# Routed feed-forwards of a four-layer decoder: the shared experts' chunks first, the router's steps in pieces beside them, the weights spread by DMA

**Trace summary.** The page is one execution under the profiler, slowest core; times in us unless marked ns, Lnnn a source line. Parts: engine busy times, 40 slices in busy tenths (PEclk is TensorE's granted clock), DMA queues, the critical chain, the costliest instruction groups (busy, mean ns, idle before and its releaser), DMA issues. The chain is left out here.

```text
span 3144.3 us, 48214 instructions
## 1 busy us (share of the span) xinstructions
PE 2904.8 (92%) x17993; PEld 1699.2 (54%) x17997; DVE 1877.9 (60%) x3657; ACT 1242.5 (40%) x1997; POOL 1230.3 (39%) x1127
## 2 busy tenths in 40 slices
PE   4899999969999889899999989989899999587999
PEld 3655655545455463355556567653355556345444
DVE  5548888842222257798895143347788885654222
ACT  3446666611111142466663122222466663523221
POOL 4228888700334024466664000004466664211000
PEclk8889999989999989999999999999999999888999
DMA  1136566514122112255563010012255553001111
GB/s 33 45 102 150 142 149 143 126 30 132 40 102 87 65 40 76 55 133 137 134 145 102 11 48 21 26 44 80 55 137 135 146 129 79 16 12 24 41 40 34
DMA packets 203011, 255.17 MB, mean 81 GB/s; under 512 B 121034, under 2 KB 142908, under 8 KB 200332
## 3 DMA queue, kind: packets, MB, share of 16 engines
q1 hardware_dynamic: 202204, 250.91, 30.7%
q10 hardware_dynamic: 576, 1.18, 0.1%
HBM read 120.52 MB, written 21.38 MB: 45 GB/s over the span
## 5 line engine op out<-in xcount | busy, mean ns | idle before, releaser
L1802 ACT ACTIVATE l2x_shared<-l2x_shared,l2x_a_low 128x1500 f32<-128x1500 f32 x112 | 173.3, 1547 | 149.8 <-DVE l2x_shared L1754 149.8
L1802 ACT ACTIVATE l1x_shared<-l1x_shared,l1x_a_low 128x1500 f32<-128x1500 f32 x112 | 173.3, 1547 | 149.5 <-DVE l1x_shared L1754 149.5
L1802 ACT ACTIVATE l0x_shared<-l0x_shared,l0x_a_low 128x1500 f32<-128x1500 f32 x112 | 173.3, 1547 | 138.5 <-DVE l0x_shared L1754 137.2
L1353 POOL TENSOR_TENSOR l2x_q_straight<-l2x_q_straight,l2x_q_crossed 128x448 f32<-128x448 f32 x48 | 54.6, 1137 | 340.3 <-DVE l2x_q_crossed L1344 340.3
L2046 DVE TENSOR_TENSOR l0f_times_up<-l0f_gate,l0f_U 128x448 f32<-128x448 f32 x64 | 39.8, 621 | 237.0 <-PE l0f_U L1964 237.0
L1666 PE MATMUL l2x_a_S_ps<-l2x_kt,l2x_a_q 64*128 64x366 f32 (+1 forms) x896 | 173.3, 502 | 1.0 <-DVE l2x_shared L1754 0.7
L1666 PE MATMUL l1x_a_S_ps<-l1x_kt,l1x_a_q 64*128 64x366 f32 (+1 forms) x896 | 173.4, 503 | 0.6 <-DVE l1x_shared L1754 0.6
L1666 PE MATMUL l0x_a_S_ps<-l0x_kt,l0x_a_q 64*128 64x366 f32 (+1 forms) x896 | 172.5, 502 | 0.6 <-DVE l0x_shared L1754 0.5
L1602 POOL COPY l1x_space<-normed 32x1024 f32<-32x1024 f32 x128 | 132.6, 1036 | 90.6 <-DVE normed L1770 83.6
L1602 POOL COPY l2x_space<-normed 32x1024 f32<-32x1024 f32 x128 | 132.6, 1036 | 88.5 <-DVE normed L1770 81.6
L2015 ACT ACTIVATE l0f_gate<-l0f_G 128x448 f32<-128x448 f32 x72 | 39.2, 544 | 310.8 <-PE l0f_G L1959 310.8
(11 more groups left out here) (678 smaller groups left out, 6718.1 us busy)
## 6 DMA issues: line engine op xcount, KB each, us to landing
l0x_space<-normed SPq DMA_DIRECT2D x128, 128.0 KB
l1x_space<-normed SPq DMA_DIRECT2D x128, 128.0 KB, 2.3
l2x_space<-normed SPq DMA_DIRECT2D x128, 128.0 KB, 2.3
l0x_space<-l0x_a_blocks SPq DMA_DIRECT2D x124, 96.0 KB, 3.6
l1x_space<-l1x_a_blocks SPq DMA_DIRECT2D x124, 96.0 KB, 3.2
l2x_space<-l2x_a_blocks SPq DMA_DIRECT2D x124, 96.0 KB, 3.0
l0f_gu<-in_L_ffn_gu SPq DMA_DIRECT2D x36, 256.0 KB, 2.6
l0x_a_q<-l0x_qa SPq DMA_DIRECT2D x32, 224.0 KB
```

What stands on the lines that cost most here:

```text
L1353: pool.tensor_tensor(straight[:, n % 2, k], straight[:, n % 2, k], crossed[:, k], ALU.add).then_inc(rotated, 1)
L1802: act.activation(p[:, n % 2], p[:, n % 2], ACT.Exp, bias=low[:, n % 2, 1:2], scale=-1.0, accum_out=den[:, b % 2, k:k + 1]).then_inc(exp_re ...
```

**Old kernel.**

| what | value |
|---|---|
| median of the 3 runs | 3149.91 us (3147.82 to 3156.69) |
| the profiled execution | 3146.17 us, span 3144.3 us |
| mean granted clock of TensorE over the span | 0.959 of full speed |
| busy: PE, PEld, DVE, ACT, POOL | 92%, 54%, 60%, 40%, 39% of the span |
| L0's router and feed-forward | from 672.5 us of the span, first G at 703.3 us, last chunk's out until about 1070 us |
| L3's router and feed-forward | from 2877.6 us, first G at 2894.3 us, until the end |

**Computes.**

```python
def _L0_ffn_ref(...):                       # 64 experts of 64 units, 2 shared of 256
    xm = x.mean(axis=1)
    h1 = gelu(xm @ te_W1.T + te_b1)
    task_dist = softmax(h1 @ te_W2.T + te_b2)
    dom = task_dist @ affinity.T
    logits = x @ Wr.T + 0.5 * dom[:, None, :]
    scores = softmax(logits)
    topk_idx = top_k(logits + router_bias, 4)
    topk_scores = scores[topk_idx]
    combine[topk_idx] = topk_scores / (topk_scores.sum() + 1e-08)
    hw = silu(x @ Wg) * (x @ Wu) * combine
    return hw @ Wd + sum((silu(x @ Sg[i]) * (x @ Su[i])) @ Sd[i])

def _L3_ffn_ref(...):                       # 16 experts of 176 units, one shared of 176
    scores = sigmoid(x @ gate_w.T) + gate_b
    weights, indices = top_k(scores, 4)
    weights = weights / weights.sum()
    routed = (silu((x @ w1_routed) * (x @ w3_routed)) * weights) @ w2_routed
    return routed + (silu(x @ w1_shared) * (x @ w3_shared)) @ w2_shared
```

**Change tried.**

- The shared chunks come first (4 in L0, 2 in L3), then the routed ones. The routers' own stages go; their steps are put between the steps of the shared chunks, by tables of positions: `products` for PE, `scalar` for ACT, `vector` for DVE. The router's PSUM is C and Y, its scratch in L0 the space that `Early` loads later.
- C, `stacked`, `pick`, the three bf16 parts and the index tables go. The weights are chosen with MAX and MATCH_REPLACE, turned in 32 bits, copied to SBUF (`kept`), stored to DRAM by a DMA, and for each routed chunk two DMAs spread the rows of its experts over the partitions that hold their units (`spread_to`, two buffers of 128 x 896). DVE multiplies by that buffer instead of C.
- The logits of L0 are made directly per token block, 3 products for each of 8 blocks, not turned and turned back. The domain shares are multiplied by the table `own` first.

```diff
         with Work(nc) as block:
             @block.sync
             def _(sp):
                 if fetch is not None:
+                    if router:
+                        router.fetch(sp)
                     for n in range(3, N):
+                        if router and n == router.SPREAD_AT:
+                            router.spread(sp)
                         sp.wait_ge(down_done, 2 * (n - 3) + 2)
                         for dst, source in fetch(n):
                             sp.dma_start(dst, source).then_inc(arrived[n % 3], 16)
+                        if router and n >= router.FIRST + 3:
+                            router.share(sp, n - 1)
                         if early:
                             early.moves(sp, n)
+                if router:
+                    sp.wait_ge(down_done, 2 * (N - 3) + 2)
+                    router.share(sp, N - 1)
                 if ending:
                     ending.fetch(sp)
                 if early:
...
-                    if where is not None:
-                        blk, j = where
-                        if k > 0:
-                            pe.wait_ge(hidden, k)
-                        pe.matmul(C[0:hid, 0:V], pick[:, j, 0:hid], stacked[:, blk, g * V:(g + 1) * V], start=True,
-                                  stop=True).then_inc(factor_ready, 1)
...
+                if router:
+                    router.begins(pe)
                 for n in range(N):
                     if fetch is not None and n > 2:
                         pe.wait_ge(arrived[n % 3], 32 * (n // 3))
                     first(n, 0)
+                    if router:
+                        router.products(pe, 4 * n)
                     if n > 0:
                         second(n - 1, 1)
+                    if router:
+                        router.products(pe, 4 * n + 1)
                     first(n, 1)
+                    if router:
+                        router.products(pe, 4 * n + 2)
...
+                        if router:
+                            router.scalar(act, k)
...
-                        if where is None:
+                        if not routed:
...
+                            if router:
+                                router.vector(dve, k)
                             continue
...
-                        dve.wait_ge(factor_ready, factored[n] * 2 + g + 1)
+                        dve.wait_ge(router.shared[n % 2], 32 * ((n - router.FIRST) // 2 + 1))
                         if n > 0:
                             dve.wait_ge(down_done, k - 1)
-                        dve.tensor_tensor(hw[0:hid, g], (a if product_first else h)[0:hid, g], C[0:hid, 0:V],
-                                          ALU.mult).then_inc(hidden, 1)
+                        dve.tensor_tensor(hw[0:hid, g], (a if product_first else h)[0:hid, g],
+                                          router.spread_to[0:hid, n % 2, g * V:(g + 1) * V], ALU.mult).then_inc(hidden, 1)
+                        router.vector(dve, k)
...
+class Choice:
...
+    def largest(self, dve, link):
+        for t in range(NT):
+            last = dve.max(self.top[:, t, :], self.vals[:, t, :])
+        link(last)
+        link(dve.memset(self.top[:, :, 4:8], -FAR))
+    def chosen(self, dve, link):
+        for t in range(NT):
+            last = dve.match_replace(self.left[:, t, :], self.top[:, t, :], self.vals[:, t, :], FAR)
+        link(last)
+    def turn_weights(self, pe, weights):
+        pe.wait_ge(self.weighed, 1)
+        for t in range(NT):
+            bank = (self.C, self.Y)[t // 4]
+            last = pe.transpose(bank[0:self.e, t % 4 * 128:(t % 4 + 1) * 128], weights[:, t, :], self.m.ident[:])
+        last.then_inc(self.weights_turned, 1)
+    def keep_weights(self, copy, eng, half):
+        eng.wait_ge(self.weights_turned, 1)
+        copy(compact(self.kept[:, half * HALF * S:(half + 1) * HALF * S]),
+             slots((self.C, self.Y)[half][0:self.e, :])).then_inc(self.weights_kept, 1)
+    def spread(self, sp):
+        sp.wait_ge(self.weights_kept, 2)
+        sp.dma_start(self.dram, self.kept[:]).then_inc(self.stored, 16)
+        sp.wait_ge(self.stored, 16)
+        for n in range(self.FIRST, self.FIRST + 2):
+            self.share(sp, n)
+    def share(self, sp, n):
+        for lane, expert in self.owners(n):
+            sp.dma_start(self.spread_to[lane, n % 2, :],
+                         self.dram[expert].partition_broadcast(lane.stop - lane.start)).then_inc(self.shared[n % 2], 16)
...
+class DomainRouter(Choice):
...
+    FIRST, SPREAD_AT = 4, 6
...
+    def owners(self, n):
+        k = 2 * (n - self.FIRST)
+        return [(slice(0, 64), k), (slice(64, 128), k + 1)]
...
+    def products(self, pe, at):
+        m, C, Y, ND = self.m, self.C, self.Y, self.ND
+        if at == 0:
+            pe.wait_ge(self.mean_ready, 1)
+            for c in range(DC):
+                last = pe.matmul(C[:, 0:B], self.te1[:, c, :], self.xm[:, c, :], start=(c == 0), stop=(c == DC - 1))
+            last.then_inc(self.h1_ready, 1)
+        if at == 2:
+            pe.wait_ge(self.gelu_ready, 1)
+            pe.matmul(C[0:B, 64:64 + ND], self.h1[:], self.te2[:], start=True, stop=False)
...
+        if at == 5:
+            pe.wait_ge(self.td_done, 1)
...
+                last = pe.matmul(bank[0:ND, :], self.td[:], self.own[:, g * 512:(g + 1) * 512], start=True, stop=True)
+            last.then_inc(self.shares_ready, 1)
+        if at == 6:
+            pe.wait_ge(self.shares_kept, 2)
+            for t in range(NT):
+                token = slice(t * 128, (t + 1) * 128)
+                pe.matmul(self.lg[:, t, :], self.shares[:, token], self.aff[:], start=True, stop=False)
                 for c in range(DC):
+                    last = pe.matmul(self.lg[:, t, :], m.ht[:, c, token], self.wr[:, c, :], start=False, stop=(c == DC - 1))
+            last.then_inc(self.logits_ready, 1)
+        if at == 12:
+            self.turn_weights(pe, self.scores)
+        if at == 20:
+            pe.wait_ge(self.weights_kept, 2)
+    def scalar(self, act, k):
+        if k == 0:
+            act.wait_ge(self.h1_ready, 1)
+            act.activation(self.h1[:], self.C[:, 0:B], ACT.Gelu, bias=self.b1[:]).then_inc(self.gelu_ready, 1)
+            load_table(act, self.m, ACT.Silu, 1)
+        if k == 1:
+            act.wait_ge(self.td_shifted, 1)
+            act.activation(self.td[:], self.td[:], ACT.Exp).then_inc(self.td_exp, 1)
+            load_table(act, self.m, ACT.Silu, 2)
+        if k == 2:
+            act.wait_ge(self.shares_ready, 1)
+            act.copy(self.shares[:, 0:512], self.C[0:self.ND, :]).then_inc(self.shares_kept, 1)
+        if k == 4:
+            act.wait_ge(self.squashed, 1)
+            act.activation(self.scores, self.scores, ACT.Exp).then_inc(self.squashed, 1)
+            load_table(act, self.m, ACT.Silu, 3)
+        if k == 6:
+            self.keep_weights(act.copy, act, 0)
+    def vector(self, dve, k):
+        link, e = self.link, self.E
+        if k == 1:
+            dve.wait_ge(self.td_ready, 1)
...
+            dve.wait_ge(self.td_exp, 1)
...
+        if k == 2:
+            dve.wait_ge(self.shares_ready, 1)
+            dve.tensor_copy(self.shares[:, 512:1024], self.Y[0:self.ND, :]).then_inc(self.shares_kept, 1)
+        if k == 3:
+            dve.wait_ge(self.logits_ready, 1)
...
+            self.largest(dve, link)
+        if k == 4:
+            self.chosen(dve, link)
+        if k == 5:
+            dve.wait_ge(self.squashed, 2)
+            link(dve.tensor_reduce(self.all[:], self.scores, AX.X, ALU.add))
...
+            dve.tensor_tensor(self.scores, self.scores, each_token(self.one, e), ALU.mult).then_inc(self.weighed, 1)
+        if k == 6:
+            self.keep_weights(dve.tensor_copy, dve, 1)
...
 def l0_ffn(nc, m, d):
...
+        router = DomainRouter(st, m, d)
+        SHARED = router.FIRST
 
         def fetch(n):
-            return [(gu[:, n % 3], d["L0_ffn_gu"][n]), (wd[:, n % 3], d["L0_ffn_down"][n])]
+            k = n - SHARED if n >= SHARED else n + 32
+            return [(gu[:, n % 3], d["L0_ffn_gu"][k]), (wd[:, n % 3], d["L0_ffn_down"][k])]
...
-        yield from l0_router(nc, m, d, stacked, pick, [part for n in range(3) for part in fetch(n)])
+        yield Head("l0f_ln", router.loads + [part for n in range(3) for part in fetch(n)])
         early = Early(nc, st, m, d)
-        gated_ffn(nc, m, "l0f_", [(128, (n // 16, n % 16), False) for n in range(32)] + [(128, None, False)] * 4,
-                  weight, fetch, stacked, pick, early)
+        gated_ffn(nc, m, "l0f_", [(128, False, False)] * SHARED + [(128, True, False)] * 32,
+                  weight, fetch, router, early)
...
+class SigmoidRouter(Choice):
...
+    FIRST, SPREAD_AT = 2, 3
...
+    def owners(self, n):
+        k, unit = divmod(128 * (n - self.FIRST), self.UNITS)
+        here = min(128, self.UNITS - unit)
+        if here == 128:
```

(56 more changed lines are left out.)

348 lines of the change are left out of this document (114 added, 234 removed).

**Forecast.** PE's own time was taken as the bound in both stages; -27.6 us in L0 and -30.1 in L3 sum to -57.7, taking the median from 3149.91 to 3092 us, range 3082 to 3108, chance 0.84.

**After the run.** Change in run time: -1.7%.

The changed kernel takes 3099.44 us (median of 4 runs, 3097.97 to 3101.56), against 3149.58 us before; the ratio is 0.983 (95% interval 0.9813 to 0.9848). That is 50.1 us less where 57.7 were forecast; the time lies in the stated range, 7.4 us over the stated value. The profiled execution took 3097.97 us (span 3096.1 us), 48.2 us of span less than before.

A forecast was written before the change was run, and what follows sets the result against it.

The forecast's parts named there:

- C's price: Slot of the bf16 product C in each routed half, counted whole on PE: 12.2 us saved in L0, 21.6 in L3.
- The routers' pieces beside the loops: Router steps on DVE and ACT, table loads included, run beside PE's work between the chunks and cost nothing.
- The logits of L0: 24 products of 64 columns between L0's chunks: 8 us taken, between 5.0 at full clock and 10.6 at the lower.
- My argument from thin runs that kept the full clock: Thin runs between wide products at 190 us kept the full clock, so L0's logits were put at the middle, 8.
- The wait for the first spread: Before L0's first routed out PE waits 2.6 us, bounds 0 and 8, plus 0.9 for a possible fall of the clock.
- The start of l0f: The slow first G and U of L0's feed-forward, 4.90 us before, left in both sums.
- l0f in sum: L0's routed feed-forward: -30.84 - 12.2 + 11.9 + 3.5 = -27.6 us.
- l3f: L3's routed feed-forward: -16.73 - 21.6 + 6.8 + 0.9 + 0.5 = -30.1 us.
- only two stages change: Only the routed feed-forwards of L0 and L3 change; the stages between them had no term in the sum.
- C (its slot stays as a gap): Rival, chance 0.03: PE is not shortened, as the next G waits for something else; 24 us saved, 3126.
- B (spreads set the pace): Rival, chance 0.03: spreads, not PE, set the pace; slower than before from a landing of 13.4 us, 3219 at 16.
- A: Rival, chance 0.09: pieces cost PE more than they free (logits, first spread, transposes, clock); saving 42 to 43 us, 3107.

The follow-up runs named there:

- experiments 2 and 3: Against the changed kernel: L0's logits in two runs with an out between, 3099.68 us; L3's logits moved behind the first G and U, 3095.64 us.
- experiment 7: L0's logits as 6 products of 512 columns, turned back afterwards, on the changed kernel with W_up's load behind the spreads: 3090.26 us.
- Experiment 1: The changed kernel with the load of W_up issued behind the first spreads: 3088.02 us.
- experiment 9: The kernel before, profiled again unchanged, and with one more 64 x 896 tensor in DRAM, written once: the latter 0.9995 of the kernel before.
- experiment 6: The changed kernel with each of L3's spreads made six times, five into a spare buffer: 3230.56 us.

**Why the prediction held, and which of its steps missed.**

- **C's price** (12.2 and 21.6): right; putting it back cost 13.06, of which 12.2 are C's, and 21.06.
- **The routers' pieces beside the loops**: right that DVE's and ACT's work is hidden, with no gap before the transposes. It was close: the last DVE step ended at 718.44, and the transposes begin at 718.52. ACT's table loads cost nothing: a load of 1.28 us at 708.76 was followed by its activation at 710.05, again without the drain of which the Trainium skill, ScalarE: Activation LUTs, What ACT_TABLE_LOAD costs, speaks.
- **The logits of L0** (8 taken between 5.0 and 10.6): mis-sized. They took 9.27 and made the out behind them 1.42 longer, 10.7 in all. In five later profiles the same came to 12.2 to 12.3, so the miss is usually larger. The Trainium skill, TensorE: Matmul & The Clock Gate, HAM oscillation, has the clock fall where thin work leaves PE waiting between its products; the trace agrees that the clock falls (0.72), but PE was busy there for 12.19 of 12.19 us. My argument from thin runs that kept the full clock was wrong here: experiments 2 and 3 show that the price moves and does not go, and experiment 7 that products of 512 columns, with the operands turned round, avoid it.
- **The wait for the first spread** (2.6 + 0.9): 2.06 us in the profile and 2.56 in the second one, neither with a fall of the clock; three other versions with W_up ahead had 2.99 to 3.07 and the fall. Experiment 1 showed the cause, W_up ahead of the store; there the estimate of 2 us for the store proved to be 3.2.
- **The start of l0f**: left in both sums as equal. The first G and U took 5.86 us where 4.90 was before, 1.0 more; that is a matter of the profile, as nine others with G and U at the start have 4.5 to 6.0.
- **l0f in sum**: -27.6 forecast, -24.98 measured. The logits cost 2.7 more than their term and the start 1.0, the wait 1.4 less than its 3.5; so one error hid half of another. **l3f**: -30.1 forecast, -30.34 and -0.16 of tail.
- **The stages between**: the step that failed most is "only two stages change". The +6.37 there is the largest part of the shortfall in the profiles (9.5 us: 57.7 forecast, 48.2 measured). Nothing in those stages was edited, so it had no term in the sum. L1's cross attention was 574.8 us before and 581.5 after; PE's longer wait there and the slower products behind it are 4.5 of these 6.7, and what makes them stays open (experiment 9).
- **The rivals**: C (its slot stays as a gap) fell with the 4.52 from out to out in the routed halves. B (spreads set the pace) is far off: the DMA share in L3's loop is 0.29, and a spread lands in 4.5 us in L0 and 4.2 in L3. Its point of 13.4 us of landing was never met, and experiment 6 showed another form of it, the DMA engines' share, with PE's waits as two thirds of the price and the clock as one. A was right in one of its four points: the logits did cost 2.7 us more, but the first wait did not grow, the transposes did not wait, and no further fall of the clock came.

**What to carry to other kernels.**

Where one engine is full in a loop, a small product in each round and the serial steps ahead of the loop are priced closely from their slots (C: 33.8 forecast, 34.1 measured), and here the sum held to 3 us in each edited stage; the stages that nobody edited moved by more. Thin products put between large ones cost more here than their own rows say: add what the large ones behind them lose at the lower clock, and try the same work as a few products of full width. A store that something waits for should be issued ahead of bulk loads that nobody needs yet.

**What was not expected of the hardware.**

- Runs of thin products of 3.7 us between wide ones (24 instructions of 64 columns) were themselves at the full clock, and the lower clock came in the wide products behind them: 3.1 us in place of 1.5.
- Before the first routed out of L0, idle times of PE of 2.06, 2.56, 2.64 and 2.67 us left the clock up, and those of 2.99, 3.06 and 3.07 brought it down, for 1.8 to 3.1 us of lost time; so did idle times of 4.6 and 5.6 us in experiment 6.
- A stage that nobody edited, L1's cross attention, was 2.5 to 6.8 us longer in all eleven profiles with the change; SP needed 5.6 to 6.9 us for the same eight issues in ten of them, and 5.0 to 5.2 without the change.
